# The last layer's routing weights in blocks two to four: spread over the partitions by DMA through DRAM

## The chip, the cores and the metric

One core of a Trainium2 chip. The metric is the device time of one execution in microseconds (us), the median of several runs; lower is better. Before the change it is 614.73 us (three runs, 613.45 to 618.5). The engines are TensorE (PE, its weight loads PEld), VectorE (DVE), ScalarE (ACT), GpSimd (POOL) and SyncE (SP), which issues transfers.

## What is computed

Two layers, each a gated cross attention (the second an alignment by dynamic time warping) and a gated feed-forward with routed experts. The change lies in the last step, the second layer's feed-forward: 8 experts, 2 chosen for a token, over 2048 tokens (4 batches of 512) of 128 features.

```python
logits = xf @ Wg
top_vals, top_idx = jax.lax.top_k(logits, TOP_K)
gate_score = jax.nn.softmax(top_vals, axis=-1)
one_hot = jax.nn.one_hot(top_idx, Wg.shape[1], dtype=xf.dtype)
comb = jnp.einsum('tke,tk->te', one_hot, gate_score) * alpha
out = jnp.zeros_like(xf)
for e in range(Wg.shape[1]):
    hdn = _layernorm(xf, ln_w[e], ln_b[e])
    a = jax.nn.gelu(hdn @ fc1_w[e] + fc1_b[e], approximate=True)
    y = a @ fc2_w[e] + fc2_b[e]
    out = out + y * comb[:, e:e + 1]
```

`comb` holds one weight for each token and expert. All experts are computed for all tokens, so the weights (most of them zero) only scale what each adds.

## The kernel before, in words

The kernel is written out engine by engine: each engine runs its own list in order, and semaphores hold an instruction until what it names is done. There is no scheduler.

**The last layer.** It runs in four blocks of 512 tokens (`block1`, b = 0 to 3). Features lie on the partitions and tokens along the row, so an operand is 128x512. A block has 32 units, u = 0 to 31: expert e = u // 4, and f = u % 4, one of four pieces of 128 of the expert's 512 hidden features. A float32 product is made of three matmuls on a high and a low half of each operand (`split_product`, L1616, L1617, L1620). In unit u TensorE makes the up product of unit u + 2 (three matmuls), then the down product of unit u (three matmuls), which adds up over the four pieces in bank 4 + e % 2 of PSUM. Between them, for one unit:

- ScalarE: gelu of the up product into `gelu` (L1476), then its rounding into `gelu_hi` (L1482)
- VectorE: what the rounding lost, `gelu_lo` (`gelu_low`, L1129); the down product waits for it (`gelu_lo_done`)

**The weights of the tokens.** An expert's output has features on the partitions, and its weight is one number for each token. So the row of 512 weights has to stand on all 128 partitions. `combT` holds the weights turned over: partition e is expert e (as high half), partition 32 + e the low half. When f is 0, TensorE multiplies a selection matrix `sel1[:, e, :]` with `combT` (`spread`, L1835), which puts expert e's row on all partitions of bank 6 + e % 2. VectorE copies it to `cbs` (`weights_copied`, L1137) in the unit where (u - 4) % 4 is 0. One unit later `weighted` (L1143) multiplies the down product with `cbs`, and one more unit later `summed` (L1151) adds it to the accumulator in `T1`. `weighted` counts `y1_used`, for which TensorE waits before it reuses bank 4 + e % 2.

**Where the weights come from.** In block 0, TensorE turns the weights over in four groups of 512 tokens (`transpose_comb_group`, L1545), group 0 at u = 5 and groups 1 to 3 at u = 13, 17 and 21 (`COMB_AT`). ScalarE copies each group to the high half (`comb_high_group`, L1364), VectorE subtracts for the low half (`comb_low_group`, L830). Group b is what block b uses.

**The end.** Behind the last units TensorE turns the accumulators back (`transpose_out`, L1831), VectorE adds them to the residual (`block_out`, L1233) between its last `weights_copied`, `weighted` and `summed`, and SP stores four pieces to `out` (L471). Before that SP has nothing to do in the last layer.

Of the kernel before, what the change touches and what calls it, by code (L numbers as in the profile page):

```python
# [14 lines left out]
ACT = mybir.ActivationFunctionType  # L15
# [5 lines left out]
P = 128  # L21
# [44 lines left out]
def build(nc, a, out, stage=9):  # L66
    ctx = ExitStack()
    with ctx:
# [6 lines left out]
        def part(name, region, words, shape):  # L75


            return nc.alloc_sbuf_tensor_at(name, shape, F32R, offset=at[region] + 4 * words)
# [105 lines left out]
        def slots(region, lo, n):  # L184
            return region[:, lo:lo + n * N].rearrange("p (s n) -> p s n", s=n)
# [28 lines left out]
        gelu = slots(R3, 0, 4)  # L214
        yt = slots(R3, 4 * N, 2)
        cbs = slots(R3, 6 * N, 2)
        gelu_hi = part("gelu_hi", "R4", 0, [P, 4, N])
        gelu_lo = part("gelu_lo", "R4", 4 * N, [P, 4, N])
        b1c = sb("b1c", [P, E1 * 4])
# [99 lines left out]
            "up1", "gelu1", "cb1", "cbs1", "gelu_hi_done", "gelu_lo_done", "down1", "y1_used", "acc1"])  # L319
        al_out, al_turned = map(sem, ["al_out", "al_turned"])  # L320
        t_hi = sem("t_hi")
        stored = sem("stored")


        T_LAT, T_X1, T_E0, T_X2, T_E1, T_OUT = range(6)

        block = ctx.enter_context(nc.Block())

# [97 lines left out]
        @block.sync  # L426
        def _(sp):
            sp.dma_start(cn[:, :, :], a["ctx_1024"].rearrange("b s d -> s b d")).then_inc(in_ctx, 16)
            for k, name in enumerate(("L0_xattn_ln_c_w", "L0_xattn_ln_c_b")):
                sp.dma_start(ln_c_rows[k:k + 1, :], a[name].rearrange("(o d) -> o d", o=1)).then_inc(in_ln_c, 16)  # L430
            sp.dma_start(wq, a["L0_xattn_Wq"]).then_inc(in_wq, 16)
            for name, src, n in (("ln_l_w", "L0_xattn_ln_l_w", 0), ("ln_l_b", "L0_xattn_ln_l_b", 0),
                                 ("bo", "L0_xattn_bo", 0), ("bs1", "L0_ffn_bs1", 0), ("bs2", "L0_ffn_bs2", 0),
                                 ("bs3", "L0_ffn_bs3", 0), ("be1", "L0_ffn_be1", 8), ("be3", "L0_ffn_be3", 8),
                                 ("ln_w", "L1_ffn_ln_w", 8), ("ln_b", "L1_ffn_ln_b", 8),
                                 ("fc2_b", "L1_ffn_fc2_b", 8), ("fc1_b", "L1_ffn_fc1_b", 32)):
                v = a[src]
                if n == 0:
                    v = v.rearrange("(o d) -> o d", o=1)
                elif name in ("be1", "be3"):  # L440
                    v = v.rearrange("(q e) i -> q (e i)", e=2)
                elif name == "fc1_b":
                    v = v.rearrange("e (f i) -> (e f) i", i=P)
                sp.dma_start(rows[COL[name]:COL[name] + max(n, 1), :], v).then_inc(in_rows, 16)
            sp.dma_start(gate_rows[:, :], a["L0_ffn_gate_w"]).then_inc(in_rows, 16)
            sp.dma_start(gains[:, 0:2], a["g_xattn"].partition_broadcast(P)).then_inc(in_small, 16)
            sp.dma_start(gains[:, 2:4], a["g_ffn"].partition_broadcast(P)).then_inc(in_small, 16)
            sp.dma_start(gate_b[:, :], a["L0_ffn_gate_b"].partition_broadcast(P)).then_inc(in_small, 16)
            sp.dma_start(alpha[:, :], a["L1_ffn_alpha"].partition_broadcast(P)).then_inc(in_small, 16)
            sp.dma_start(wg1[:, :], a["L1_ffn_Wg"]).then_inc(in_small, 16)  # L450
            sp.dma_start(we1[:, :, :], a["L0_ffn_We1"].rearrange("e d i -> d e i")).then_inc(in_e0, 16)
            sp.dma_start(we3[:, :, :], a["L0_ffn_We3"].rearrange("e d i -> d e i")).then_inc(in_e0, 16)
            sp.dma_start(we2[:, :, :], a["L0_ffn_We2"].rearrange("(q e) i d -> (e i) q d", e=2)).then_inc(in_e0, 16)
            for k in (0, LO):
                sp.dma_start(be2[k:k + E0, :], a["L0_ffn_be2"]).then_inc(in_e0, 16)
            sp.dma_start(ws1[:, :], a["L0_ffn_ws1"]).then_inc(in_e0, 16)
            sp.dma_start(ws2[:, :], a["L0_ffn_ws2"]).then_inc(in_e0, 16)
            sp.dma_start(ws3[:, :], a["L0_ffn_ws3"]).then_inc(in_e0, 16)

            sp.wait_ge(score_done, 3 * 4 * B)  # L460
            sp.dma_start(fc1, a["L1_ffn_fc1_w"].rearrange("e d f -> d e f")).then_inc(in_fc1, 16)
            sp.dma_start(fc2, a["L1_ffn_fc2_w"].rearrange("e (f i) d -> i e f d", i=P)).then_inc(in_fc2, 16)

            sp.wait_ge(dtw_init, 1)
            sp.wait_ge(cost_sqrt, len(COST_BANKS))
            for c in range(G16):
                sp.dma_start(*skewed(c, True)).then_inc(skew[c], 16)

            for g in range(4):
                sp.wait_ge(t_evac, 4 * T_OUT + g + 1)  # L470
                sp.dma_start(ov[:, 4 * g:4 * g + 4, :], X[:, 4 * g:4 * g + 4, :]).then_inc(stored, 16)  # L471
            sp.wait_ge(stored, 64)
# [191 lines left out]
        def _(v):  # L664
# [471 lines left out]
                v.wait_ge(cb1, E1 * b + e + 1)  # L1136
                v.tensor_copy(cbs[:, e % 2, :], bank(6 + e % 2)).then_inc(cbs1, 1)  # L1137

            def weighted(b, e):
                n = E1 * b + e  # L1140
                v.wait_ge(cbs1, n + 1)
                v.wait_ge(down1, 4 * n + 8)
                v.scalar_tensor_tensor(out=yt[:, e % 2, :] if e else accumulator(b), in0=bank(4 + e % 2),  # L1143
                                       scalar=col("fc2_b", e), in1=cbs[:, e % 2, :],
                                       op0=ALU.add, op1=ALU.mult).then_inc(y1_used, 1)

            def summed(b, e):
# [62 lines left out]
            def block1(b, lo=3, last=False):  # L1210
                for u in range(lo, 35):
                    if not (last and u > 31):
                        gelu_low(b, u)


                    e, step = (u - 4) // 4, u % 4
                    if last and u > 31 and u < 34:
                        block_out(u - 32)
                    if u > 3 and step == 0:
                        weights_copied(b, e)  # L1220
                    if u > 3 and step == 1:
                        weighted(b, e)
                    if step == 2 and e:
                        summed(b, e)
                    if lo > 3 and u - 1 in COMB_AT:
                        g = COMB_AT[u - 1]
                        comb_low_group(4 + g, g, 6 + ((u - 1) // 4 + 1) % 2, E1)

            def block_out(g):

# [14 lines left out]
        def _(s):  # L1245
# [239 lines left out]
            for u in range(32):  # L1485
                gelu_unit(0, u)
                gelu_high(0, u)
                if u == 1:
                    s.wait_ge(route, R_COMB0 + R_GAP1)
                    s.activation(half_tanh, gap, ACT.Tanh, scale=0.5).then_inc(route_exp, 1)  # L1490
                if u == 6:
                    comb_high_group(4, 0, 7, E1)
                if u - 1 in COMB_AT:
                    g = COMB_AT[u - 1]
                    comb_high_group(4 + g, g, 6 + ((u - 1) // 4 + 1) % 2, E1)
            with s.Fori(1, B) as b:
                for u in range(32):
                    gelu_unit(b, u)
# [4 lines left out]
        def _(pe):  # L1503
# [334 lines left out]
            def block1(b, first=False, last=False):  # L1838
                for u in range(32):
                    e, f = u // 4, u % 4  # L1840
                    if last and u > 29:
                        transpose_out(u - 30)

                    free = (y1_used, E1 * b + e + 1) if f == 0 else None
                    if not (last and u > 29):
                        up_unit1(b, u + 2, free)
                    if first and u == 5:
                        pe.wait_ge(route, R_COMB0 + R_L1)
                        transpose_comb_group(comb1, 0, 7, E1)
                    if first and u == 7:  # L1850
                        pe.wait_ge(comb_lo, 5)
                        spread(0, 0)
                        spread(0, 1)
                    if first and u in COMB_AT:
                        pe.wait_ge(cbs1, e)
                        transpose_comb_group(comb1, COMB_AT[u], 6 + (e + 1) % 2, E1)
                    if f == 0 and not (first and e < 2):
                        if first and u - 3 in COMB_AT:
                            pe.wait_ge(comb_lo, 4 + COMB_AT[u - 3] + 1)
                        spread(b, e)  # L1860
                    pe.wait_ge(gelu_lo_done, 32 * b + u + 5)
                    split_product(bank(4 + e % 2), fc2_hi[:, e, f, :], fc2_lo[:, e, f, :], gelu_hi[:, f, :],
                                  gelu_lo[:, f, :], start=(f == 0), stop=(f == 3)).then_inc(down1, 1)
# [42 lines left out]
```

## Time and profile before

| what | before |
|---|---|
| median of three runs | 614.73 us |
| the profiled execution, whole | 615.95 us |
| the profiled execution, span of its instructions | 613.5 us |
| TensorE busy | 498.7 us, 81% |
| VectorE busy | 452.8 us, 74% |
| ScalarE busy | 343.6 us, 56% |

The spread has 32 instructions on TensorE, 8 in each block; `weights_copied` has 32 on VectorE. In a row of the trace, matmuls overlap: the start of one is nearer to the start of the one before than its duration says. `PS` is PSUM; `R` stands for several regions of SBUF, among them `gelu`, `cbs` and the expert outputs.

### The profile page before, as it was taken

What the parts mean: (1) busy time and instruction counts of PE and PEld (TensorE: products, weight loads), DVE (VectorE), ACT (ScalarE), POOL (GpSimd) and SP (SyncE); (2) the same over time, 40 slices, a digit from 0 to 9 for tenths busy, and PEclk for the clock granted to TensorE, in tenths of its full rate; (3) what the DMA queues carried; (4) which work ended last, traced back from release to release, by engine and by line L of the source; (5) the groups of instructions that cost most, each with busy time, mean ns of one, the idle gap of its engine ahead of it and who ended that gap; (6) DMA issues with size and microseconds to landing.
All of it is one profiled execution on the core that took longest, in us unless ns stands there. A gap on an engine that the chain in (4) does not pass through costs nothing.

```text
span 613.5 us, 8801 instructions
## 1 busy us (share of the span) xinstructions
PE 498.7 (81%) x2691; PEld 382.4 (62%) x2691; DVE 452.8 (74%) x1177; ACT 343.6 (56%) x613; POOL 111.8 (18%) x159
## 2 busy tenths in 40 slices
PE   4987899869889999986930006999899999999996
PEld 3646666554866777753630006786578888888884
DVE  3667977952588787778368987667887787787787
ACT  1567554443325555544425000257689999999994
POOL 6067633205360000000000000634400000000000
PEclk8799999988789999998855557979999999999999
DMA  8300000053000000000010000000000000000001
GB/s 250 87 2 1 1 0 0 1 173 100 2 1 1 1 0 0 1 0 1 5 42 1 0 1 2 0 1 2 0 2 0 2 1 0 0 0 1 0 1 68
DMA packets 11295, 11.45 MB, mean 19 GB/s; under 512 B 5323, under 2 KB 8191, under 8 KB 11007
## 3 DMA queue, kind: packets, MB, share of 16 engines
q1 hardware_dynamic: 9807, 8.11, 4.8%
q10 hardware_dynamic: 1456, 2.95, 1.4%
q8 instruction: 17, 0.28, 0.2%
q14 instruction: 15, 0.12, 0.1%
HBM read 9.35 MB, written 1.05 MB: 17 GB/s over the span
## 4 chain that ended last, share of the span: by engine, by line
PE 62%; DVE 25%; ACT 5%; issue 4%; DMA 2%; ACTq 1%; DVEq 0%
PE PS L1616 14%; PE PS L1620 13%; PE PS L1617 13%; PE PS L1655 6%; PE PS L1528 4%; DVE sums L766 2%; DVE R L955 2%; PE PS L1579 2%; DVE R L1075 2%; PE PS L1538 2%; DVE R L764 2%; DVE R L770 1%; DMA cn<-in_ctx 1%; DVE stats L687 1%; PE PS L1835 1%
## 5 line engine op out<-in xcount | busy, mean ns | idle before, releaser
L1129 DVE TENSOR_TENSOR gelu_lo<-R,gelu_hi 128x512 fp32r<-128x512 f32 x128 | 93.1, 729 | 36.6 <-ACT gelu_hi L1482 33.3
L1476 ACT ACTIVATE R<-PS,b1c 128x512 f32<-128x512 f32 x128 | 88.0, 687 | 18.9 <-PE PS L1620 13.8
L1528 PE MATMUL PS<-ident 128*128 128x128 f32 x316 | 39.9, 291 | 62.6 <-DVE R L1075 61.0
L1482 ACT ACTIVATE gelu_hi<-R 128x512 fp32r<-128x512 f32 x128 | 80.9, 632 | 4.1
L1528 PEld LDWEIGHTS PS<-ident 128*128 128x128 f32 x316 | 39.2, 207 | 62.8 <-DVE R L1075 61.1
L1616 PE MATMUL PS<-gelu_hi,fc_lo 128*128 128x512 f32 x128 | 52.3, 409 | 4.2 <-DVE gelu_lo L1129 4.1
L1620 PE MATMUL PS<-x_hi,fc_hi 128*128 128x512 f32 (+1 forms) x128 | 51.4, 401 | 0.2 <-DVE T L1143 0.2
L1616 PE MATMUL PS<-x_hi,fc_lo 128*128 128x512 f32 (+1 forms) x128 | 51.5, 402 | 0.0
L1617 PE MATMUL PS<-x_lo,fc_hi 128*128 128x512 f32 (+1 forms) x128 | 50.9, 398 | 0.0
L1617 PE MATMUL PS<-gelu_lo,fc_hi 128*128 128x512 f32 x128 | 50.4, 394 | 0.0
L1620 PE MATMUL PS<-gelu_hi,fc_hi 128*128 128x512 f32 x128 | 50.2, 392 | 0.0
L1327 ACT ACTIVATE R<-PS 128x512 f32<-128x512 f32 x32 | 17.5, 596 | 41.0 <-PE PS L1642 41.0
L1380 ACT ACTIVATE A<-PS,cols 128x512 f32<-128x512 f32 x36 | 24.8, 689 | 24.9 <-PE PS L1620 24.7
L1655 PE MATMUL PS<-R,Bs 128*128 128x512 f32 (+1 forms) x80 | 36.7, 615 | 0.7 <-ACT R L1330 0.7
L1616 PEld LDWEIGHTS PS<-gelu_hi,fc_lo 128*128 128x128 f32 x128 | 24.1, 188 | 13.1 <-DVE gelu_lo L1129 8.0
L1642 PE MATMUL PS<-ident,R 128*128 128x128 f32 (+1 forms) x160 | 21.7, 285 | 13.0 <-DVE R L770 12.9
L1462 ACT ACTIVATE R<-jrow,span 77x512 f32<-77x512 f32 x4 | 2.6, 711 | 51.1 <-DVE span L1107 51.1
L644 POOL TENSOR_TENSOR fc_lo<-R,fc_hi 128x512 fp32r<-128x512 f32 x8 | 11.1, 1390 | 109.8 <-DVE R L1111 97.3
L1390 ACT ACTIVATE glu_hi<-A 128x512 fp32r<-128x512 f32 x36 | 22.7, 631 | 13.9 <-DVE A L909 13.9
L909 DVE TENSOR_TENSOR A<-A,PS 128x512 f32<-128x512 f32 x32 | 22.0, 688 | 10.1 <-PE PS L1700 9.8
L913 DVE TENSOR_TENSOR glu_lo<-A,glu_hi 128x512 fp32r<-128x512 f32 x36 | 24.9, 693 | 5.4 <-ACT glu_hi L1390 4.0
L1642 PEld LDWEIGHTS PS<-ident,R 128*128 128x128 f32 (+1 forms) x160 | 18.2, 143 | 17.0 <-issue 12.4
(353 smaller groups left out, 1183.0 us busy)
## 6 DMA issues: line engine op xcount, KB each, us to landing
R<-in_L_ffn_fc_w SPq DMA_DIRECT2D x1, 2048.0 KB, 9.3
we<-in_L_ffn_We SPq DMA_DIRECT2D x3, 512.0 KB, 7.7
X<-in_x ACTq DMA_DIRECT2D x1, 1024.0 KB, 5.7
R<-in_L_xattn_Wkv ACTq DMA_DIRECT2D x1, 1024.0 KB, 8.2
out<-X SPq DMA_DIRECT2D x4, 256.0 KB, 2.5
R<-in_L_xattn_Wq SPq DMA_DIRECT2D x1, 512.0 KB, 8.7
wo<-in_L_xattn_Wo ACTq DMA_DIRECT2D x1, 512.0 KB, 7.2
ws<-in_L_ffn_ws SPq DMA_DIRECT2D x3, 64.0 KB, 4.3
```

The source lines that it names most:

```text
L913: v.tensor_tensor(glu_lo[:, u % 3, :], glu[:, u % 3, :], glu_hi[:, u % 3, :].bitcast(F32), ALU.subtract).then_inc(glu_lo_done, 1)
L1129: v.tensor_tensor(gelu_lo[:, u % 4, :], gelu[:, u % 4, :], gelu_hi[:, u % 4, :].bitcast(F32), ALU.subtract).then_inc(gelu_lo_done, 1)
L1380: s.activation(silu[:, u % 3, :], bank(u % 3), ACT.Silu, bias=col("be1", u - 1) if u else col("bs1")).then_inc(silu0, 1)
L1390: s.activation(glu_hi[:, u % 3, :], glu[:, u % 3, :], ACT.Copy).then_inc(glu_hi_done, 1)
L1476: s.activation(gelu[:, u % 4, :], bank(u % 4), ACT.Gelu_apprx_tanh, bias=b1c[:, u:u + 1]).then_inc(gelu1, 1)
L1482: s.activation(gelu_hi[:, u % 4, :], gelu[:, u % 4, :], ACT.Copy).then_inc(gelu_hi_done, 1)
L1528: pe.matmul(bank(k, P), ident[:, :], ident[:, :], start=True, stop=True)
L1616: pe.matmul(dst, w_lo, x_hi, start=start, stop=False)
L1617: pe.matmul(dst, w_hi, x_lo, start=False, stop=False)
L1620: return pe.matmul(dst, w_hi, x_hi, start=False, stop=stop)
L1642: ins = pe.transpose(bank(PT_BANKS[g], P, KC[q], P * (q % 4)), Et[:, j, P * q:P * q + KC[q]], ident[:, :])
L1655: ins = pe.matmul(bank(6), Bs[0:kc, q, :], PT[0:kc, q, :], start=(q == 0), stop=(q == len(KC) - 1))
```

## The change

In blocks 1 to 3 no spread is made and nothing is copied to `cbs`. ScalarE writes groups 1 to 3 of `combT` as plain float32, with no low half. SP stores each group (8 x 512) to a DRAM tensor `comb_rows`, and then loads each expert's row back onto all 128 partitions, 256 KB into one of eight slots in SBUF (`spread_rows`, in the first layer's expert weights and selection matrix, which are no longer read there). The slot of expert e is loaded for block b when `weighted` of block b - 1 and expert e is done. `weighted` reads the slot and waits for its load (`spread_in`). Block 0 is as before but for the missing low halves of the other groups.

```diff
+        spread_rows = [w[:, :, :].rearrange("p e f -> p (e f)")[:, N * k:N * k + N]
+                       for w in (we1, we3, we2, sel0_words) for k in range(2)]
...
+        comb_stored = [sem(f"comb_stored{b}") for b in range(B)]
+        spread_in = [sem(f"spread_in{e}") for e in range(E1)]
...
+        comb_rows = nc.dram_tensor("comb_rows", (E1, B * N), F32).ap()
...
+            for b in range(1, B):
+                sp.wait_ge(comb_hi, 4 + b + 1)
+                sp.dma_start(comb_rows[:, N * b:N * b + N], combT_words[0:E1, N * b:N * b + N]).then_inc(comb_stored[b], 16)
+            for b in range(1, B):
+                sp.wait_ge(comb_stored[b], 16)
+                for e in range(E1):
+                    if b > 1:
+                        sp.wait_ge(y1_used, 2 + E1 * (b - 1) + e + 1)
+                    sp.dma_start(spread_rows[e], comb_rows[e, N * b:N * b + N].partition_broadcast(P)
+                                 ).then_inc(spread_in[e], 16)
...
-            def weighted(b, e):
+            def weighted(b, e, first=True):
                 n = E1 * b + e
-                v.wait_ge(cbs1, n + 1)
+                if first:
+                    v.wait_ge(cbs1, n + 1)
+                else:
+                    v.wait_ge(spread_in[e], 16 * b)
                 v.wait_ge(down1, 4 * n + 8)
...
-                                       scalar=col("fc2_b", e), in1=cbs[:, e % 2, :],
+                                       scalar=col("fc2_b", e), in1=cbs[:, e % 2, :] if first else spread_rows[e],
...
-                    if u > 3 and step == 0:
+                    if lo > 3 and step == 0:
                         weights_copied(b, e)
                     if u > 3 and step == 1:
-                        weighted(b, e)
+                        weighted(b, e, lo > 3)
...
-                    if lo > 3 and u - 1 in COMB_AT:
-                        g = COMB_AT[u - 1]
-                        comb_low_group(4 + g, g, 6 + ((u - 1) // 4 + 1) % 2, E1)
...
-                    comb_high_group(4 + g, g, 6 + ((u - 1) // 4 + 1) % 2, E1)
+                    s.wait_ge(combT_done, 4 + g + 1)
+                    s.activation(combT_words[0:E1, N * g:N * g + N], bank(6 + ((u - 1) // 4 + 1) % 2, parts=E1), ACT.Copy
+                                 ).then_inc(comb_hi, 1)
...
-                    if f == 0 and not (first and e < 2):
+                    if f == 0 and first and e > 1:
                         if first and u - 3 in COMB_AT:
-                            pe.wait_ge(comb_lo, 4 + COMB_AT[u - 3] + 1)
+                            pe.wait_ge(comb_hi, 4 + COMB_AT[u - 3] + 1)
                         spread(b, e)
```

TensorE in block 3, a unit with f = 0, before: the up product (`x_hi` in), the spread, the down product (`gelu_hi` in).

```order
L1616 MATMUL PS<-x_hi,fc_lo 128x512
L1617 MATMUL PS<-x_lo,fc_hi 128x512
L1620 MATMUL PS<-x_hi,fc_hi 128x512
L1835 MATMUL PS<-combT,sel_51 128x512
L1616 MATMUL PS<-gelu_hi,fc_lo 128x512
L1617 MATMUL PS<-gelu_lo,fc_hi 128x512
L1620 MATMUL PS<-gelu_hi,fc_hi 128x512
```

The same place of the changed kernel, whose lines are numbered some 20 higher:

```order
L1635 MATMUL PS<-x_hi,fc_lo 128x512
L1636 MATMUL PS<-x_lo,fc_hi 128x512
L1639 MATMUL PS<-x_hi,fc_hi 128x512
L1635 MATMUL PS<-gelu_hi,fc_lo 128x512
L1636 MATMUL PS<-gelu_lo,fc_hi 128x512
L1639 MATMUL PS<-gelu_hi,fc_hi 128x512
```

The spread is gone and the two products follow on each other; in blocks 1 to 3 this is so in 24 units.

VectorE at the end of block 3, before: the last `gelu_low`, `block_out` (out is `X`), the copy to `cbs`, `block_out`, `weighted`, `summed` (out is `T`), `block_out` twice.

```order
L1129 TENSOR_TENSOR gelu_lo<-R,gelu_hi 128x512
L1233 SCALAR_TENSOR_TENSOR X<-PS,tg,X 128x512
L1137 COPY R<-PS 128x512
L1233 SCALAR_TENSOR_TENSOR X<-PS,tg,X 128x512
L1143 SCALAR_TENSOR_TENSOR R<-PS,cols,R 128x512
L1151 TENSOR_TENSOR T<-T,R 128x512
L1233 SCALAR_TENSOR_TENSOR X<-PS,tg,X 128x512 x2
```

And with the change, with what each waits for:

```order
L1146 TENSOR_TENSOR gelu_lo<-R,gelu_hi 128x512 [waits gelu_hi_done]
L1250 SCALAR_TENSOR_TENSOR X<-PS,tg,X 128x512 [waits t_done] x2
L1163 SCALAR_TENSOR_TENSOR R<-PS,cols,sel_words 128x512 [waits down1,spread_in7]
L1171 TENSOR_TENSOR T<-T,R 128x512 [waits acc1,y1_used]
L1250 SCALAR_TENSOR_TENSOR X<-PS,tg,X 128x512 [waits t_done] x2
```

The copy between the first two `block_out` is gone, and `weighted` reads a slot (`sel_words`) and waits for its load.

SP between the last transfers of the alignment and the output, with the change (before, nothing stands there): three stores, then the loads of blocks 1 and 2, then those of block 3, then the output.

```order
L477 DMA comb_rows<-combT_words 8x512 [waits comb_hi] x3
L483 DMA we<-comb_rows 128x512 [waits comb_stored1]
L483 DMA we<-comb_rows 128x512 x5
L483 DMA sel_words<-comb_rows 128x512 x2
L483 DMA we<-comb_rows 128x512 [waits y1_used,comb_stored2]
L483 DMA we<-comb_rows 128x512 [waits y1_used] x5
L483 DMA sel_words<-comb_rows 128x512 [waits y1_used] x2
L483 DMA we<-comb_rows 128x512 [waits y1_used,comb_stored3]
L483 DMA we<-comb_rows 128x512 [waits y1_used] x5
L483 DMA sel_words<-comb_rows 128x512 [waits y1_used] x2
L488 DMA out<-X 128x512 [waits t_evac] x4
```

SP's queue is worked off in this order, and the output's transfers stand behind all the loads.

## Rows read from the trace of the kernel before

**Rows 1.** The page, its first part: span, busy time of TensorE

```profile
span 613.5 us, 8801 instructions
...
PE 498.7 (81%) x2691; PEld 382.4 (62%) x2691; DVE 452.8 (74%) x1177; ACT 343.6 (56%) x613; POOL 111.8 (18%) x159
```

**Rows 2.** Windows: from:to, length, busy PE, PEld, DVE, ACT, POOL, PEclk, DMA

```profile
467.00:514.00 47.00, 47.00 (x204) 38.07 (x203) 36.65 (x56) 42.92 (x66) 0.00 (x0) 1.00 0.00 1
...
440.00:460.00 20.00, 20.00 (x91) 15.53 (x90) 16.62 (x26) 17.65 (x29) 0.00 (x0) 1.00 0.00 1
```

**Rows 3.** Timeline of PE (start, duration): first spread of blocks 1, 2, 3

```profile
468.65 0.39 PE L1835 MATMUL PS<-combT,sel 128*128 x1
...
514.99 0.39 PE L1835 MATMUL PS<-combT,sel 128*128 x1
...
561.34 0.39 PE L1835 MATMUL PS<-combT,sel 128*128 128x512 f32 x1
```

**Rows 4.** Line L1835, all spreads: duration in ns, least/median/most

```profile
L1835 PE MATMUL PS<-combT,sel x32: 389/393/397, 425.4 to 601.9; 128*128 128x512 f32 x16, 128*128 x16
```

**Rows 5.** Timeline of PE in block 1, around a spread and after

```profile
491.59 0.39 PE L1620 MATMUL PS<-x_hi,fc_hi 128*128 x1
491.82 0.39 PE L1835 MATMUL PS<-combT,sel 128*128 x1
492.05 0.39 PE L1616 MATMUL PS<-gelu_hi,fc_lo 128*128 128x512 f32 x1
...
493.21 0.40 PE L1620 MATMUL PS<-x_hi,fc_hi 128*128 x1
...
496.23 0.40 PE L1616 MATMUL PS<-gelu_hi,fc_lo 128*128 128x512 f32 x1
```

**Rows 6.** Timeline of ACT in the same stretch: gelu and its rounding

```profile
493.64 0.69 ACT L1476 ACTIVATE R<-PS,b1c 128x512 f32<-128x512 f32 x1 [0.27 <-PE PS L1620]
494.37 0.63 ACT L1482 ACTIVATE gelu_hi<-R 128x512 fp32r<-128x512 f32 x1
```

**Rows 7.** Timeline of DVE in the same stretch: the remainder of that gelu

```profile
495.03 0.69 DVE L1129 TENSOR_TENSOR gelu_lo<-R,gelu_hi 128x512 fp32r<-128x512 f32 x1 [0.33 <-ACT gelu_hi L1482]
```

**Rows 8.** Timeline of ACT in block 0: two gelus in a row

```profile
441.98 0.68 ACT L1476 ACTIVATE R<-PS,b1c 128x512 f32<-128x512 f32 x1
...
443.22 0.67 ACT L1476 ACTIVATE R<-PS,b1c 128x512 f32<-128x512 f32 x1
```

**Rows 9.** Timeline of all engines at the end

```profile
605.35 0.60 PE L1831 MATMUL PS<-ident,T 128*128 128x128 f32 x4
605.71 0.75 DVE L1233 SCALAR_TENSOR_TENSOR X<-PS,tg,X 128x512 f32<-128x512 f32 x1
...
606.38 0.68 DVE L1137 COPY R<-PS 128x512 f32<-128x512 f32 x1
606.42 0.39 PE L1620 MATMUL PS<-gelu_hi,fc_hi 128*128 128x512 f32 x1
...
606.97 0.74 DVE L1233 SCALAR_TENSOR_TENSOR X<-PS,tg,X 128x512 f32<-128x512 f32 x1
607.63 0.74 DVE L1143 SCALAR_TENSOR_TENSOR R<-PS,cols,R 128x512 f32<-128x512 f32 x1
```

**Rows 10.** Timelines of ACT and DVE: group 3's copy, block 1's first weighted

```profile
452.96 0.59 ACT L1364 ACTIVATE combT<-PS 8x512 fp32r<-8x512 f32 x1 [0.71 <-PE PS L1545]
...
475.25 0.74 DVE L1143 SCALAR_TENSOR_TENSOR T<-PS,cols,R 128x512 f32 x1
```

**Rows 11.** The page, DMA issues: count, KB each, us to landing

```profile
R<-in_L_ffn_fc_w SPq DMA_DIRECT2D x1, 2048.0 KB, 9.3
...
out<-X SPq DMA_DIRECT2D x4, 256.0 KB, 2.5
R<-in_L_xattn_Wq SPq DMA_DIRECT2D x1, 512.0 KB, 8.7
```

**Rows 12.** The page, DMA queues: packets, MB, share of 16 engines

```profile
q8 instruction: 17, 0.28, 0.2%
```

## The prediction

> **What bounds the kernel now.** I began with the page: the execution spans 613.5 us and TensorE is busy for 81% of it [rows 1]. That share mixes stages, so I went to the busy time by windows, to the part where the change lies, the last layer (from about 410 us to the end). There TensorE is busy without a gap: 47.00 of 47 us at a granted clock of 1.00 (the 2.4 GHz level), with ScalarE at 42.92 and VectorE at 36.65; the first block's second half shows the same, 20.00 of 20 us [rows 2]. So in the three blocks that are changed, a TensorE instruction less should be time less, unless another engine is close behind.
>
> How much one instruction is worth is not its duration, since matmuls overlap. The timeline of TensorE gives the spacing. The first spread of blocks 1, 2 and 3 starts at 468.65, 514.99 and 561.34 us [rows 3]: 46.34 and 46.35 us a block. A block is 32 units of six matmuls and eight spreads, 200 matmuls, so 92.69 / 400 = 0.2317 us each, with no room for a pause at the loop's branch. Around one spread the same is seen directly: the matmul ahead of it starts at 491.59, the spread at 491.82, the next at 492.05 [rows 5].
>
> Then I asked who is next behind TensorE. A unit of the chain is up product (TensorE), gelu and its rounding (ScalarE), the remainder gelu_lo (VectorE), down product (TensorE). Without a spread TensorE needs 6 x 0.2317 = 1.390 us a unit.
>
> **What is removed from TensorE.** 24 spreads (8 experts in blocks 1 to 3); the eight of block 0 stay, as the new condition on `spread` leaves them. The profile gives one spread 393 ns [rows 4], and 24 x 0.393 = 9.4 us is the upper bound. The lower bound is 0, if another engine takes the time. The spacing gives 24 x 0.2317 = 5.56 us, and this is what I take, because each spread lies in an unbroken row of matmuls at that spacing.
>
> The Trainium skill bears on this price ("TensorE: Matmul & The Clock Gate", section "Back-to-back issue gap"): it gives a warm isolated 512-column matmul 512 / 2.4 + 2.5 = 216 ns from start to start, and a sustained stream about 131 ns. By the first, as an estimate, the 24 would be worth 5.2 us, by the second 3.1 us. The trace does not agree with the second: its stream runs at 0.2317 us, and the measured spacing decides.
>
> Do ScalarE and VectorE hold at 1.390 us? ScalarE's own pace is seen in block 0, where it catches up and waits for nothing: one gelu starts at 441.98 and the next at 443.22, 1.24 us a unit [rows 8]. That leaves 0.15 us a unit. For the length of the chain I take a unit that already has no spread in it: the last up matmul starts at 493.21 [rows 5], gelu at 493.64 and rounding at 494.37 [rows 6], gelu_lo at 495.03 for 0.69 us [rows 7], so it is ready at 495.72; the down product that needs it starts at 496.23 [rows 5]. The slack is 0.51 us, and this is the slack that every unit will have. So TensorE stays the bound and the 5.56 us are kept.
>
> **What is removed from VectorE.** 24 copies from PSUM into `cbs`. During the blocks they are hidden behind TensorE: worth nothing. One lies on the path: behind the last products VectorE ends the kernel alone. It starts `block_out` at 605.71, the copy of block 3's expert 7 at 606.38, the second `block_out` at 606.97 and `weighted` at 607.63 [rows 9]. The copy holds the row for 606.97 - 606.38 = 0.59 us. When it goes, the second `block_out` moves to 606.38; its transposes began at 605.35 and last 0.60, so they are done at 605.95. `weighted` then comes to 607.04; the last down matmul starts at 606.42 and is done by 606.81 [rows 9]. Nothing new holds it, and all behind it, the last output transfers too, moves 0.59 us ahead. Bounds: 0 and 0.68, the copy's duration.
>
> The three subtractions that made the low half of the weights in block 0 also go, and the spreads there wait for the copy on ScalarE only. TensorE has no gap there [rows 2], so this is worth 0. ScalarE's three copies stay, of the same shape and to another type: 0.
>
> **What is added.** Three stores (16 KB each) and 24 loads (256 KB each, 128 rows of 2 KB) on SP's queue, and a wait of VectorE for each load in place of the wait for the copy. What would be late behind such a wait is `weighted`, behind it the following gelu_lo, and so TensorE. The stores go first, the last after ScalarE's copy at 452.96 + 0.59 = 453.55 us; block 1's loads are queued behind all three. The first is used at 475.25 us [rows 10], about 21 us later, and after that one is used every 46.35 / 8 = 5.8 us (5.6 without the spreads). The trace has no broadcast load of this size. The nearest rows: the output stores, also 256 KB, land in 2.5 us; 512 KB with other loads beside it took 8.7 us, which is 4.4 us per 256 KB; 2048 KB took 9.3 us, 1.2 us per 256 KB [rows 11]. So store plus first load are between 5 us (two of 2.5) and some 13 us (8.7 + 4.4), under the 21; and the queue's pace is between 1.2 and 4.4 us a load, under 5.6. Blocks 2 and 3 have their loads released a whole block (some 44 us) ahead, when `weighted` of the block before has read the slot. The output stores stand behind the last load on SP, which is released by block 3's start, over 40 us ahead. Cost taken: 0; ends kept: 0 and what the second rival costs.
>
> **The sum.** 5.56 + 0.59 = 6.15 us. The profiled execution took 615.95 us, 613.5 of span and 2.45 around it; it becomes 609.8. The median of the runs is 614.73, 1.22 below that execution, so the forecast for the median is 614.73 - 6.15 = 608.6 us, 1.0% faster. About 1% is also what a measurement of this kernel can tell from no change.
>
> **Rivals.** (1) ScalarE and VectorE take the gain back. Three plain units in a row are seen now, then a spread gives 0.23 us of rest; later there are 96. For it: ScalarE is busy 91% of the window [rows 2]. Against: its free pace of 1.24 us and the slack of 0.51 us. If half of the 5.56 us is lost, the time is 614.73 - 2.78 - 0.59 = 611.4; if all, 614.1: the change would then move work off TensorE and do nothing for the time.
>
> (2) Slower than before: an engine stands because its instructions come late. Instructions are themselves fetched by DMA, 17 packets and 0.28 MB on one queue over the span [rows 12], 16 KB each, and block 1's eight loads put 2 MB on the same 16 engines at about 456 us. If TensorE's fetch falls there and waits for the whole burst, it stands for up to the 9.3 us of the 2048 KB transfer [rows 11]: 608.6 + 9.3 = 617.9. It decides from 6.15 us of standing. Against: the fetches are short and few, 0.002 x 16 x 613.5 / 17 = 1.2 us of one engine apiece [rows 12], and the loads are spread over 16 engines in pieces of 2 KB, so that a fetch should wait for a few pieces, not for the burst. The Trainium skill ("Runtime: NRT & Kernel Launch", section "Instruction fetch mechanics") says that an engine streams its code in 16 KiB blocks through a DMA queue, and that a taken branch out of the loaded window stalls for a fetch. By that rule the loop's branches could stall already; the equal 46.34 and 46.35 us of [rows 3] show no such stall.
>
> (3) The loads come too late after all. It decides from 21 us for store and first load, or from 5.6 us a load in the long run. Say 6.0 us a load: 24 x 0.4 = 9.6 us are lost, of which the first load's lead, 21 - 13 = 8 us at the least, hides most; 608.6 + 1.6 = 610.2. Against: no row comes near 6.0 us for 256 KB.
>
> **Chances.** Forecast 0.74, with a range of its own from 607.0 to 610.2 (a quarter of a per cent either way, as two of the three runs shown lie 0.2% apart); rival 1 0.17; rival 2 0.06; rival 3 0.03. The range from 606.5 to 612.0 takes the forecast and the half-lost gain. Faster by over 1% means below 608.58, which cuts the forecast's case in its middle: 0.39 of it, 0.40 with the rounding. Within 1%: the other half, rival 1 and the harmless part of rivals 2 and 3, 0.54. Slower: 0.06.
>
> **What would show it.** Right: TensorE's up-product groups in blocks 1 to 3 stay at 0.2317 us a matmul, so equal places of two blocks lie 192 x 0.2317 = 44.5 us apart instead of 46.35; no wait of VectorE on a load; the second `block_out` straight behind the first; loads landing in 2 to 5 us. Wrong: TensorE waiting for gelu_lo in blocks 1 to 3 (rival 1), any engine idle with "issue" near 456 us (rival 2), VectorE's `weighted` waiting on DMA (rival 3).

## The result and the profile after

The changed kernel takes 607.63 us in the median (606.23 to 611.62, six runs), the kernel before 614.12 us (613.36 to 618.5, six runs on the same chip). The ratio is 0.9881, with an interval of 0.9841 to 0.992: 1.2% faster. The medians lie 6.49 us apart, 1.06% of 614.12 us, which is inside that interval; the forecast was 6.15 us.

| what | before | after |
|---|---|---|
| median of the runs compared | 614.12 us | 607.63 us |
| span of the profiled execution | 613.5 us | 604.4 us |
| start of the last layer in it | 409.84 us | 406.89 us |
| from there to the end | 203.66 us | 197.51 us |
| TensorE busy | 498.7 us | 494.4 us |
| VectorE busy | 452.8 us | 437.9 us |

The page of the changed kernel, parts 1, 3 and 6 (against [rows 1, 11, 12]):

```profile
span 604.4 us, 8749 instructions
...
PE 494.4 (82%) x2667; PEld 380.3 (63%) x2667; DVE 437.9 (72%) x1150; ACT 343.1 (57%) x613; POOL 111.7 (18%) x159
...
q8 instruction: 17, 0.28, 0.2%
...
we<-comb_rows SPq DMA_DIRECT2D x18, 256.0 KB, 3.1
...
sel_words<-comb_rows SPq DMA_DIRECT2D x6, 256.0 KB, 3.3
...
out<-X SPq DMA_DIRECT2D x4, 256.0 KB, 2.5
```

TensorE has 24 matmuls fewer and VectorE 27 instructions fewer (24 copies, three subtractions). In the median, the 24 loads land in about 3.2 us.

The span is 9.1 us shorter, but 2.95 us of that lie ahead of the last layer (which starts, in these tables, with the first matmul of its first up product), where nothing was changed. A second profile of the kernel before (below) shows that this part varies from execution to execution. So the parts of the last layer are compared, by the first `weighted` of each block. Timeline of VectorE after (the one that writes `T` is the first of a block):

```profile
472.33 0.74 DVE L1163 SCALAR_TENSOR_TENSOR T<-PS,cols,we 128x512 f32 x1
...
516.71 0.74 DVE L1163 SCALAR_TENSOR_TENSOR T<-PS,cols,we 128x512 f32 x1
...
561.08 0.74 DVE L1163 SCALAR_TENSOR_TENSOR T<-PS,cols,we 128x512 f32<-128x512 f32 x1
```

A block is 44.38 us long, where it was 46.34 and 46.35 [rows 3]. The windows (length, busy time of PE, PEld, DVE, ACT, POOL, granted clock, share of DMA, GB/s) show TensorE as full as in [rows 2], and nothing of the loads in it:

```profile
451.00:462.00 11.00, 11.00 (x48) 8.74 (x47) 8.13 (x13) 10.11 (x16) 0.00 (x0) 1.00 0.83 135
...
500.00:544.00 44.00, 44.00 (x192) 35.76 (x191) 31.29 (x48) 41.92 (x65) 0.00 (x0) 1.00 0.15 48
```

The first window holds most of the burst of block 1's eight loads (by the trace's DMA packets it lasts from 451.7 to 465.9 us), with the DMA engines busy 83% of the time; TensorE stays at 11.00 of 11 us. In the second, 192 matmuls stand in 44 us. ScalarE has risen to 95% (41.92 of 44), VectorE has fallen to 71%.

The end of the kernel, timeline of VectorE (against [rows 9]):

```profile
596.52 0.69 DVE L1146 TENSOR_TENSOR gelu_lo<-R,gelu_hi 128x512 fp32r<-128x512 f32 x1
597.13 1.40 DVE L1250 SCALAR_TENSOR_TENSOR X<-PS,tg,X 128x512 f32<-128x512 f32 x2
598.45 0.74 DVE L1163 SCALAR_TENSOR_TENSOR R<-PS,cols,sel_words 128x512 f32<-128x512 f32 x1
```

From the first `block_out` to `weighted` it is 598.45 - 597.13 = 1.32 us, where it was 607.63 - 605.71 = 1.92 us: 0.60 us less, the copy's place.

### The profile page after: what moved, and what is told of

The parts are those of the page before. It is cut to its first block, busy times and chain, and to the rows that moved or that the text cites. A ratio compares the mean times of both kernels' runs of the same rounds, so it can differ in the third digit from the quotient of the medians.

```text
span 604.4 us, 8749 instructions
## 1 busy us (share of the span) xinstructions
PE 494.4 (82%) x2667; PEld 380.3 (63%) x2667; DVE 437.9 (72%) x1150; ACT 343.1 (57%) x613; POOL 111.7 (18%) x159
## 3 DMA queue, kind: packets, MB, share of 16 engines
q10 hardware_dynamic: 1456, 2.95, 1.4%
## 4 chain that ended last, share of the span: by engine, by line
PE 62%; DVE 25%; ACT 6%; issue 4%; DMA 2%; ACTq 1%; DVEq 0%
PE PS L1635 14%; PE PS L1639 13%; PE PS L1636 13%; PE PS L1674 6%; PE PS L1547 4%; DVE sums L783 2%; DVE R L972 2%; DVE R L1092 2%; PE PS L1598 2%; DVE R L781 2%; PE PS L1557 2%; DVE R L787 1%; DMA cn<-in_ctx 1%; DVE stats L704 1%; PE PS L1719 1%
## 5 line engine op out<-in xcount | busy, mean ns | idle before, releaser
L1547 PE MATMUL PS<-ident 128*128 128x128 f32 x316 | 41.2, 297 | 59.8 <-DVE R L1092 58.2
L1547 PEld LDWEIGHTS PS<-ident 128*128 128x128 f32 x316 | 40.7, 213 | 60.0 <-DVE R L1092 58.3
```

The costliest lines, as they stand in the source:

```text
L1547: pe.matmul(bank(k, P), ident[:, :], ident[:, :], start=True, stop=True)
```

## The experiments

Eight kernels were run. Since the start of the last layer varies, each is read both by its ratio to the kernel before (run on the same chip) and by its profile, in distances inside the last layer. The column "to block 1's first weighted" counts from the layer's start, the last column from there to the end of the span. All times are in us:

| kernel | ratio to before, 95% interval | last layer starts | to block 1's first weighted | block 1 to 2 | block 2 to 3 | block 3's first to last weighted | whole last layer |
|---|---|---|---|---|---|---|---|
| before | 1 | 409.84 | 65.41 | 46.34 | 46.35 | 39.69 | 203.66 |
| before again | 0.9972, 0.9945 to 1.0 | 410.93 | 66.12 | 46.34 | 46.35 | 39.69 | 204.37 |
| changed | 0.9881, 0.9841 to 0.992 | 406.89 | 65.44 | 44.38 | 44.37 | 37.37 | 197.51 |
| spreads back | 0.9995, 0.996 to 1.003 | 409.12 | 65.59 | 46.35 | 46.34 | 39.10 | 203.28 |
| copies back | 0.9885, 0.9847 to 0.9922 | 405.79 | 65.75 | 44.38 | 44.37 | 37.97 | 198.41 |
| one ScalarE operation more | 0.9894, 0.9859 to 0.993 | 406.89 | 65.53 | 44.72 | 44.74 | 37.44 | 198.31 |
| two ScalarE operations more | 1.0174, 1.0118 to 1.023 | 406.94 | 66.06 | 50.01 | 50.00 | 41.40 | 213.36 |
| loads doubled | 0.9889, 0.9839 to 0.9939 | 412.19 | 65.30 | 44.37 | 44.37 | 37.38 | 197.31 |
| loads late | 0.9979, 0.9952 to 1.0006 | 408.57 | 70.16 | 45.50 | 44.37 | 37.38 | 203.33 |
| block 0 too | 0.9869, 0.9826 to 0.9911 | 409.47 | 64.47 | 44.38 | 44.37 | 37.38 | 196.53 |

**The spreads back on TensorE, alone.**

```diff
-                    if f == 0 and first and e > 1:
+                    if f == 0 and not (first and e < 2):
                         if first and u - 3 in COMB_AT:
                             pe.wait_ge(comb_hi, 4 + COMB_AT[u - 3] + 1)
-                        spread(b, e)
+                        spread(b if first else 0, e)
```

> The changed kernel, but TensorE makes the 24 spreads of blocks 1 to 3 again (always from block 0's columns, so that no low half is needed); nobody reads them, the weights still come by DMA. Theory (the gain is TensorE's slots): the first weighted of blocks 1 and 3 lie 2 x 46.35 us apart again instead of 2 x 44.38, and the kernel is 24 x 0.2317 = 5.6 us slower than the changed one, 0.6 us faster than before. Rival (the gain is VectorE's copies and its wait on the spread): still 44.4 us a block, time as the changed one.

Measured: the blocks are 46.35 and 46.34 us long again, and the ratio to before is 0.9995. Two spreads of block 1 in TensorE's timeline of this kernel:

```profile
502.64 0.39 PE L1639 MATMUL PS<-x_hi,fc_hi 128*128 x1
502.87 0.39 PE L1854 MATMUL PS<-combT,sel 128*128 128x512 f32 x1
503.10 0.39 PE L1635 MATMUL PS<-gelu_hi,fc_lo 128*128 128x512 f32 x1
...
508.67 0.39 PE L1854 MATMUL PS<-combT,sel 128*128 128x512 f32 x1
```

They stand 5.80 us apart, an expert's share of 46.35 us, and each sits in the row at 0.23 us, as before the change. VectorE has no copies and waits for no spread in this kernel, and the gain is gone all the same but for the end (39.10 against 39.69 us, the 0.59 us of the last copy). So the gain in the blocks is TensorE's slots. The 0.6 us that are left are too little for the ratio to tell.

**The copies back on VectorE, alone.**

```diff
-            def weights_copied(b, e):
-                v.wait_ge(cb1, E1 * b + e + 1)
+            def weights_copied(b, e, first=True):
+                if first:
+                    v.wait_ge(cb1, E1 * b + e + 1)
+                else:
+                    v.wait_ge(cbs1, E1 * b + e - 1)
...
-                    if lo > 3 and step == 0:
-                        weights_copied(b, e)
+                    if u > 3 and step == 0:
+                        weights_copied(b, e, lo > 3)
```

> The changed kernel, but VectorE makes the 24 copies from PSUM to cbs again, of what stands in the bank, and nobody reads them; no spreads. Theory: the copies are hidden behind TensorE, blocks stay 44.4 us apart; only the last copy lies on the path, +0.6 us at the end (from the last gelu_lo to the last weighted 2.5 us instead of 1.9). Rival (VectorE's relief gave the gain): blocks up to 46.35 us apart, +5 us or more.

Measured: blocks of 44.38 and 44.37 us, as in the changed kernel, and 37.97 instead of 37.37 us in the last stretch. VectorE's timeline of this kernel at the end:

```profile
596.34 0.75 DVE L1253 SCALAR_TENSOR_TENSOR X<-PS,tg,X 128x512 f32<-128x512 f32 x1
597.00 0.68 DVE L1157 COPY R<-PS 128x512 f32<-128x512 f32 x1
597.60 0.74 DVE L1253 SCALAR_TENSOR_TENSOR X<-PS,tg,X 128x512 f32<-128x512 f32 x1
598.26 0.74 DVE L1166 SCALAR_TENSOR_TENSOR R<-PS,cols,sel_words 128x512 f32<-128x512 f32 x1
```

The copy holds the row for 597.60 - 597.00 = 0.60 us there, and 23 other copies cost nothing.

**More work on ScalarE: how much room is left?** The second of two kernels has 2 in place of the 1 in `range(1)` and as the factor in the wait.

```diff
+        extra = wo[0:S, 0:4, :].rearrange("p q d -> p (q d)")
...
+            s.sem_inc(extra_done, 1)
             with s.Fori(1, B) as b:
                 for u in range(32):
                     gelu_unit(b, u)
                     gelu_high(b, u)
+                    if u % 4 == 3:
+                        for k in range(1):
+                            s.wait_ge(extra_done, 1 * (E1 * (b - 1) + u // 4) + k + 1)
+                            s.activation(extra, jrow[:, :], ACT.Copy).then_inc(extra_done, 1)
```

> The changed kernel with one more ScalarE operation (77x512 copy in SBUF, about 0.6 us) for each expert of blocks 1 to 3, 24 in all, read by nobody. Theory (ScalarE can go at 1.24 us a unit and TensorE sets 1.39, so 0.15 us of room a unit, 0.6 us an expert): 0 to 2 us slower. Rival (ScalarE is the next bound already, with no room): 24 x 0.6 = 14 us slower.

> As the run before, with two more ScalarE operations for each expert, 1.2 us of work against 0.6 us of room. Theory: ScalarE becomes the bound, 24 x 0.6 = 14 us slower than the changed kernel. Rival (no room at all): 24 x 1.2 = 29 us slower. Rival (more room than seen): under 5 us.

Measured: with one, a block grows from 44.38 to 44.72 and 44.74 us, and the whole last layer by 0.8 us. With two it grows to 50.0 us, and the last layer by 15.9 us. ScalarE's timeline, first with one, then with two:

```profile
502.24 0.61 ACT L1525 ACTIVATE wo<-jrow 77x512 f32<-77x512 f32 x1
502.76 0.67 ACT L1495 ACTIVATE R<-PS,b1c 128x512 f32<-128x512 f32 x1
...
507.83 0.61 ACT L1525 ACTIVATE wo<-jrow 77x512 f32<-77x512 f32 x1
```

```profile
499.86 1.28 ACT L1525 ACTIVATE wo<-jrow 77x512 f32<-77x512 f32 x2
501.04 0.67 ACT L1495 ACTIVATE R<-PS,b1c 128x512 f32<-128x512 f32 x1
...
502.28 0.67 ACT L1495 ACTIVATE R<-PS,b1c 128x512 f32<-128x512 f32 x1
...
503.52 0.67 ACT L1495 ACTIVATE R<-PS,b1c 128x512 f32<-128x512 f32 x1
...
504.85 0.69 ACT L1495 ACTIVATE R<-PS,b1c 128x512 f32<-128x512 f32 x1
...
506.11 1.28 ACT L1525 ACTIVATE wo<-jrow 77x512 f32<-77x512 f32 x2
```

With one, an expert takes 5.59 us, of which the extra copy holds 502.76 - 502.24 = 0.52; four units take 5.07, or 1.27 us each. With two, 6.25 - 1.18 = 5.07 us again. TensorE's pace is 44.375 / 32 = 1.387 us a unit. So the room is 0.12 us a unit or 0.48 us an expert, and the first extra copy (0.52) just overfills it. The theory holds in its mechanism, but the room is 0.48 us and not 0.6.

The 1.27 is not ScalarE's own pace, though. With two, the first three gelus of an expert start 1.24 us apart (501.04, 502.28, 503.52), and only the fourth takes 1.33 us (504.85). The waits of this kernel from block 1 on, and one row of TensorE's timeline, show what holds the fourth:

```profile
PE PS L1642 <- DVE gelu_lo L1148: 9.4, 22, 0.4
```

```profile
504.42 0.40 PE L1646 MATMUL PS<-x_hi,fc_hi 128*128 x1
```

TensorE waits 0.4 us for gelu_lo once in each expert, which the changed kernel does not do in these blocks. The up product that the fourth gelu needs then ends at 504.42 + 0.40 = 504.82, and the gelu starts at 504.85. So the 0.09 us over 1.24 come from ScalarE, VectorE and TensorE waiting for one another in a ring, and not from ScalarE alone.

**Twice the bytes.**

```diff
+        more = wo[:, :, :].rearrange("p (k q) d -> p k (q d)", k=2)
...
                                  ).then_inc(spread_in[e], 16)
+                    m = E1 * (b - 1) + e
+                    if m > 1:
+                        sp.wait_ge(more_in[m % 2], 16 * (m // 2))
+                    sp.dma_start(more[:, m % 2, :], comb_rows[e, N * b:N * b + N].partition_broadcast(P)
+                                 ).then_inc(more_in[m % 2], 16)
```

> The changed kernel with each of the 24 loads followed by one more of the same 256 KB into SBUF that nobody reads: twice the bytes on the queue and the DMA engines. Theory (the loads are hidden with far room, and do not disturb the engines): within 0.3 us of the changed kernel, blocks 44.4 us apart. Rival (loads already near their due time, or they slow the engines or the fetch of instructions): block 1's first weighted late, or more than 44.5 us a block; some us slower.

Measured: 65.30 us to block 1's first `weighted`, 44.37 us a block, and a ratio like the changed kernel's. A window in which the DMA engines are busy 90% of the time:

```profile
470.00:478.00 8.00, 8.00 (x36) 6.53 (x35) 6.39 (x10) 7.64 (x12) 0.00 (x0) 1.00 0.90 150
```

TensorE has no gap in it, and its clock stays at 1.00. Neither the loads' time nor their traffic comes near the path, even at twice the bytes.

**The first loads late.**

```diff
                 sp.wait_ge(comb_stored[b], 16)
+                if b == 1:
+                    sp.wait_ge(up1, 32 + 8)
```

> The changed kernel, but SP holds block 1's loads back until the up product of block 1's unit 7 is done (about 473.1 us on the changed kernel's scale), so that the first load lands some 3 us later, at 476.5, 4.2 us behind the time at which weighted took it (472.33). Theory (a load that is late holds VectorE, behind it gelu_lo, and TensorE after its 0.5 us of slack): 3.5 to 4.5 us slower, once. Rival (TensorE has other products to go on with): under 1 us.

Measured: the ratio is 0.9979, and the last layer takes 203.33 us, 5.8 more than the changed kernel: more than was expected. VectorE's timeline and then TensorE's:

```profile
478.73 0.75 DVE L1165 SCALAR_TENSOR_TENSOR T<-PS,cols,we 128x512 f32 x1 [4.89 <-DMA we<-comb_rows]
```

```profile
475.49 0.40 PE L1641 MATMUL PS<-x_hi,fc_hi 128*128 x1
480.13 0.50 PE L1637 MATMUL PS<-gelu_hi,fc_lo 128*128 128x512 f32 x1 [4.24 <-DVE gelu_lo L1148]
...
480.70 0.55 PE L1641 MATMUL PS<-gelu_hi,fc_hi 128*128 128x512 f32 x1
481.05 0.63 PE L1637 MATMUL PS<-x_hi,fc_lo 128*128 x1
481.48 0.63 PE L1638 MATMUL PS<-x_lo,fc_hi 128*128 x1
...
484.04 0.47 PE L1638 MATMUL PS<-x_lo,fc_hi 128*128 x1
484.35 0.40 PE L1641 MATMUL PS<-x_hi,fc_hi 128*128 x1
484.58 0.39 PE L1637 MATMUL PS<-gelu_hi,fc_lo 128*128 128x512 f32 x1
```

VectorE waits 4.89 us for the load, and TensorE, which lives 0.5 us longer on what was ready, waits 4.24 us for gelu_lo behind it. This much was expected (a load 4.2 us late, less 0.5 us of slack). But soon after the wait the matmuls start 0.43 us apart instead of 0.23, from 481.05 to 484.04 us. The windows show why:

```profile
476.00:480.00 4.00, 0.00 (x0) 0.00 (x0) 1.27 (x3) 1.24 (x2) 0.00 (x0) 1.00 0.81 162
480.00:484.00 4.00, 3.87 (x10) 3.08 (x11) 1.32 (x4) 1.32 (x2) 0.00 (x0) 0.60 1.00 138
484.00:488.00 4.00, 4.00 (x18) 3.25 (x17) 3.04 (x5) 3.08 (x5) 0.00 (x0) 0.98 1.01 158
```

TensorE did nothing from 476 to 480 us, and for most of the next 4 us its granted clock is the lower level (1.2 GHz). From 480.70 to 484.04 us TensorE advances by eight matmuls, which at the full clock take 8 x 0.231 = 1.85 us: it took 3.34 us, 1.5 us more. With the wait of 4.24 that is 5.7 of the 5.8 us.

**Block 0 too: the version that goes further.** Its diff, shortened:

```diff
+            sp.wait_ge(comb_plain, 1)
+            sp.dma_start(comb_rows[:, 0:N], comb0).then_inc(comb_stored[0], 16)
+            sp.wait_ge(comb_stored[0], 16)
+            for e in range(2, E1):
+                sp.dma_start(spread_rows[e], comb_rows[e, 0:N].partition_broadcast(P)).then_inc(spread_in[e], 16)
...
+                    s.activation(comb0, bank(6, parts=E1), ACT.Copy).then_inc(comb_plain, 1)
...
+                        for q in range(4):
+                            pe.transpose(bank(6, P, E1, P * q), comb1[:, q, 0:E1], ident[:, :])
                         transpose_comb_group(comb1, 0, 7, E1)
...
-                    if f == 0 and first and e > 1:
-                        if first and u - 3 in COMB_AT:
-                            pe.wait_ge(comb_hi, 4 + COMB_AT[u - 3] + 1)
-                        spread(b, e)
```

> The changed kernel, going further: in block 0 too the weights of experts 2 to 7 come by DMA; only experts 0 and 1 are spread on TensorE. Group 0 is turned over twice (four small transposes more) and ScalarE makes one more 8x512 copy for the store. Theory (every spread in the dense part is worth its slot): 6 x 0.2317 = 1.4 us faster than the changed kernel, less up to 0.6 us if the extra copy on ScalarE delays the first units: 0.8 to 1.4 us faster. Rival (block 0 is bound by ScalarE and VectorE, not by TensorE's slots): same as the changed kernel.

Measured: the way to block 1's first `weighted` is 64.47 instead of 65.44 us and the last layer 196.53 instead of 197.51: 1.0 us faster by the profile, in the range given. But between the changed kernel, copies back and loads doubled, whose TensorE has the same work there, the same stretch differs by 0.45 us (65.30 to 65.75), so the gain is some 0.8 to 1.3 us. By the runs the ratio is 0.9869 against 0.9881, with intervals that overlap nearly whole, so the runs can't tell the two apart. It is the fastest version here by its profile only.

**The kernel before, once more.**

> The kernel before, profiled once more. In the two profiles at hand the last layer begins at 409.84 us (before) and 406.89 us (changed), though nothing ahead of it was changed. If that 2.95 us is the execution's own variation, this profile's last layer can begin anywhere about 406 to 410 us, and from there to the end it again takes 203.7 us, 6.2 us more than in the changed kernel (197.5). If the change did it, the last layer begins at 409.8 us again.

Measured: the last layer begins at 410.93 us, a little beyond the range that was expected, and takes 204.37 us. The 0.7 us over the first profile lie ahead of block 1's first `weighted`; the blocks are 46.34 and 46.35 us, as in the first profile to the last digit. Over the ten profiles of the table the start of the last layer lies between 405.79 and 412.19 us, and the latest and the earliest of these (loads doubled, copies back) are both versions of the changed kernel that change nothing ahead of it. So the 2.95 us lie within what executions of one code differ by there, and are not counted for the change. What varies there was not followed up. The runs of this kernel against those of the very same kernel gave 0.9972, so a ratio can't tell differences of 0.3%.

## Why the prediction was right

**The bound.** TensorE's row was the bound, and stayed it: 44.00 of 44 us busy after the change. The slack of the chain, put at 0.51 us for every unit, is 0.50 us after the change: gelu_lo is ready at 502.23 + 0.69 = 502.92 us, and the down product that needs it starts at 503.42:

```profile
502.23 0.69 DVE L1146 TENSOR_TENSOR gelu_lo<-R,gelu_hi 128x512 fp32r<-128x512 f32 x1
...
503.42 0.40 PE L1635 MATMUL PS<-gelu_hi,fc_lo 128*128 128x512 f32 x1
```

**24 spreads.** Put at 24 x 0.2317 = 5.56 us. Measured: 46.345 - 44.375 = 1.97 us in each of two blocks, 0.246 us a spread; in block 3 the seven spreads up to the last `weighted` are worth 39.10 - 37.37 = 1.73 us (spreads back against changed), 0.247 each. Taken for all 24, that is 5.91 us. The upper bound by the duration (9.4 us) and the lower (0) were both far off; the spacing was the right price, 6% too low. The spread itself stood 0.23 us from the matmul on either side [rows 5], so the missing 0.35 us are in the other matmuls, which stand 44.375 / 192 = 0.2311 us apart without spreads among them, where the mean of all was 0.2317. Why they close up by 0.6 ns each is open; the rows are given to 10 ns. The 131 ns of the Trainium skill ("TensorE: Matmul & The Clock Gate", section "Back-to-back issue gap") would make it, as an estimate, 3.1 us; no run here shows that pace for a 512-column matmul. Its 216 ns of the isolated matmul lie nearer, 7% below the measured spacing.

**The last copy.** Put at 0.59 us; measured 0.60, by its removal and by its return.

**Block 0.** Put at 0. The way to block 1's first `weighted` is 65.41 us before and 65.44 after, though one spread (block 1's first) is missing in it. This stretch begins at TensorE's lower clock (the granted clock is 0.82 from 406 to 425 us before the change), and in the two profiles of the kernel before it differs by 0.71 us, so a quarter of a microsecond can't be read from it.

**The loads.** Put at 0, rightly, but one number was off: they were to land in 2 to 5 us. The changed kernel's line of the 18 loads into `we`, with its last row on landing, says:

```profile
L483 SPq DMA_DIRECT2D we<-comb_rows x18: 319/320/1275, 451.2 to 545.2; - x18
...
DMA to landing us min/median/max: 3.0/3.2/10.5
```

In the burst of eight a load takes up to 10.5 us. It costs nothing: the whole burst has landed by about 466 us, and block 1's first `weighted` starts at 472.33.

**The rivals.** ScalarE did not become the bound. Its own pace is the 1.24 us of [rows 8], but the room beside it was 0.12 us a unit and not 0.15, since the fourth gelu of an expert also waits for TensorE once ScalarE has more to do. In the changed kernel from block 1 on, VectorE never waits for a load, and TensorE waits once, 1.3 us at the very end for the last accumulator, where it waited 1.9 us before the change (the line after, then the line before):

```profile
PE PS L1850 <- DVE T L1171: 1.3, 1, 1.3
```

```profile
PE PS L1831 <- DVE T L1151: 1.9, 1, 1.9
```

The late instruction fetch was not seen, with as many fetches (17) as in [rows 12], with the burst and with the doubled loads. One fetch even fell into the burst. The DMA queues of the changed kernel from 462 to 464 us (packets, MB, share of 16 engines), the loads and the fetch:

```profile
q1 hardware_dynamic: 195, 0.35, 99.4%
q8 instruction: 1, 0.02, 2.9%
```

The fetch took 0.029 x 16 x 2 = 0.93 us of one engine, under the 1.2 us of the prediction, and TensorE stands nowhere near it. Which engine's fetch it was, and whether it had waited before it began, is not shown. The equal blocks alone, which the prediction gave against a stall at the loop's branch, would not exclude one, since each block could hold the same stall. TensorE's starts exclude one: from 470 to 590 us, which takes in the loop's turn from block 1 to block 2, no two are more than 0.24 us apart, before or after the change.

Rival 3 counted a late load at its length, which was too little: with the late loads a single wait of 4.9 us cost 5.8 us, the clock's part included.

**The number.** The parts were right, but the agreement to some tenths is luck. From its start to its end the last layer is 6.15 us shorter than in the first profile of the kernel before, the forecast to the digit, and 6.86 us shorter than in the second; the stretch ahead of block 1 alone moves by 0.7 us, and the interval of the ratio is 2.4 us wide to either side.

**The chances.** Faster by over 1% was given 0.4, as the sum came out on the very edge; 1.2% is just beyond it. By the parts measured, 5.91 + 0.60 = 6.5 us, it is 1.06% of 614.12.

## What to carry to other kernels

Price a removed matmul by the spacing of starts in an unbroken row, not by its duration, and check that the row is unbroken at that place: here 0.23 us against 0.39 in the row of the trace. A broadcast that TensorE makes with a selection matrix can go to an idle DMA queue if what is spread is known early enough: here the first load was issued 21 us ahead of its use and block 1's burst took 14 us, so the loads cost nothing, and twice their bytes cost nothing either. A load that came some 5 us late cost more than its lateness. Before taking more off TensorE, measure the room of the next engine by giving it work until it hurts: the chain through ScalarE has 0.12 us a unit left here, so, as an estimate, some 0.12 / 1.387 = 9% of TensorE's row can still go before that chain sets the pace.

## What the runs showed of the hardware

One wait of TensorE cost more than its length (loads late): after 4.24 us without a matmul the granted clock of the window from 480 to 484 us was 0.60, and the matmuls stood 0.43 us apart until the clock was back at its higher level, 1.5 us more. DMA engines busy for 83% to 101% of their time, with 135 to 158 GB/s, left no gap in TensorE's row and had no effect on the spacing of matmuls at the full clock (0.23 us). A load of 256 KB, one row of 2 KB put on 128 partitions, lands in 3.2 us in the median and took up to 10.5 us in a burst of eight. An instruction fetch of 16 KB inside that burst took 0.93 us of one DMA engine.
